# Causal masking of transposed scores in an adaLN attention and mixture-of-experts block: matmul bias replaced by a GpSimd select on the probabilities

**Profiler page.** The page is one execution under the profiler, slowest core; times in us unless marked ns, Lnnn a source line. Parts: engine busy times, 40 slices in busy tenths (PEclk is TensorE's granted clock), DMA queues, the critical chain, the costliest instruction groups (busy, mean ns, idle before and its releaser), DMA issues.

```text
span 587.6 us, 9023 instructions
## 1 busy us (share of the span) xinstructions
PE 505.5 (86%) x2734; PEld 290.6 (49%) x2735; DVE 279.7 (48%) x681; ACT 217.3 (37%) x452; POOL 164.1 (28%) x208
## 2 busy tenths in 40 slices
PE   3958697999898989989966899899999999999900
PEld 1422353456554646456344466466666666666600
DVE  5458664766688668795373362112121212112128
ACT  1320254665476546756823222222222222222200
POOL 3410011112432265237166027411111111111112
PEclk9875697999898999999977899999999999999965
DMA  8399572807362092756671013311111111111067
GB/s 292 107 127 249 133 141 50 137 5 129 43 125 37 37 189 86 92 159 241 211 247 53 21 54 123 103 45 37 53 40 50 44 45 45 45 45 45 27 204 242
DMA packets 45991, 61.09 MB, mean 104 GB/s; under 512 B 5024, under 2 KB 35940, under 8 KB 45960
## 3 DMA queue, kind: packets, MB, share of 16 engines
q1 hardware_dynamic: 42168, 50.29, 36.1%
q0 software_dynamic: 3792, 10.40, 5.1%
HBM read 41.54 MB, written 19.14 MB: 103 GB/s over the span
## 4 chain that ended last, share of the span: by engine, by line
PE 57%; DMA 13%; issue 9%; DVE 9%; POOL 6%; SPq 4%; ACT 2%; DVEq 0%; POOLq 0%; ACTq 0%
PE mx L858 21%; PE st L873 10%; DMA arena<-split_dram 5%; PE pv L995 5%; PE mx L951 4%; PE st L978 3%; SPq L503 3%; DMA split_dram<-arena 3%; PE pv L864 3%; PE misc L930 2%; DMA expert_dram<-arena 2%; POOL routed_dram L683 2%; PE mx L955 2%; DVE row_max L1236 1%; PE st L852 1%
## 5 line engine op out<-in xcount | busy, mean ns | idle before, releaser
L858 PE MATMUL mx<-arena 128*128 x312 | 148.5, 599 | 3.4 <-DVE arena L1165 2.8
L1236 DVE TENSOR_REDUCE row_max<-mx 128x1 f32<-128x512 f32 (+3 forms) x176 | 108.4, 637 | 47.9 <-PE mx L955 46.2
L773 ACT ACTIVATE arena<-st 128x512 f32<-128x512 f32 (+1 forms) x176 | 92.7, 555 | 57.2 <-PE st L982 54.8
L1174 DVE TENSOR_TENSOR arena<-arena,mx 128x512 f32<-128x512 f32 x39 | 26.9, 689 | 176.9 <-PE mx L858 170.0
L951 PE MATMUL mx<-arena 96*128 96x128 bf16 (+3 forms) x256 | 70.5, 334 | 24.7 <-DMA arena<-split_dram 19.5
L623 POOL DMA_INDIRECT expert_dram<-arena x39 | 37.5, 963 | 184.3 <-ACT arena L716 183.4
L858 PEld LDWEIGHTS mx<-arena 128*128 128x128 f32 x312 | 56.3, 192 | 44.8 <-issue 42.9
L873 PE MATMUL st<-arena 128*128 x312 | 73.9, 380 | 2.4 <-ACT arena L709 2.4
L873 PEld LDWEIGHTS st<-arena 128*128 128x128 f32 x312 | 59.1, 190 | 27.2 <-issue 21.2
L978 PE MATMUL st<-arena 99*128 99x512 bf16 (+3 forms) x256 | 62.6, 304 | 0.2 <-ACT arena L773 0.2
L716 ACT ACTIVATE arena<-st,arena 128x256 f32<-128x256 f32 x39 | 18.5, 475 | 108.5 <-PE st L873 92.3
(11 more groups left out here) (171 smaller groups left out, 574.7 us busy)
## 6 DMA issues: line engine op xcount, KB each, us to landing
arena<-split_dram SPq DMA_DIRECT2D x96, 128.0 KB, 6.2
arena<-w SPq DMA_DIRECT2D x24, 512.0 KB, 9.9
split_dram<-arena SPq DMA_DIRECT2D x16, 384.0 KB, 2.3
arena<-routed_dram SPq DMA_DIRECT2D x39, 129.0 KB, 2.1
arena<-expert_dram SPq DMA_DIRECT2D x16, 256.0 KB, 5.4
xs<-x SPq DMA_DIRECT2D x4, 512.0 KB, 8.4
mods<-mod_dram SPq DMA_DIRECT2D x1, 2048.0 KB, 9.3
out<-xs SPq DMA_DIRECT2D x8, 256.0 KB, 2.2
```

Source lines behind the costliest of these rows:

```text
L773: act.activation(probs[k][:, h0:h0 + nh, :], src, ACT.Exp).then_inc(exp_done, 1)
L858: ins = pe.matmul(bank[:, :], xg_cols[:, j, :], w, start=(j == 0), stop=(j == DK - 1))
L1236: dve.tensor_reduce(row_max[:, u % 2, i, h0:h0 + nh], mx[f % 2][:, 0:nh * w].rearrange("p (h s) -> p h s", h=nh), AX_X, ALU.max).then_inc( ...
```

**Starting point.**

| | us |
|---|---|
| median of 3 runs | 592.33 |
| lowest, highest | 588.95, 596.39 |
| the profiled execution: its span | 587.6 |
| busy in the span: TensorE matmul, VectorE, ScalarE, GpSimd | 505.5, 279.7, 217.3, 164.1 |
| busy from 60 to 340 us, score matmul L978 with 512 / 384 / 256 / 128 columns | 24.3, 20.0, 12.4, 6.2 |
| busy from 60 to 340 us, mask matmul L982 with 128 / 256 columns | 28.5, 8.9 |

**Task.**

```python
B, T, D, NH, E, TOP_K = 4, 512, 256, 16, 8, 2        # head width 16, expert width 512
mod = (silu(c) @ wmod).reshape(B, 6, 1, D)            # sa, ca, ga, sb, cb, gb
h = layernorm(x) * (1 + ca) + sa
q, k, v = (heads(h @ W.T) for W in (Wq, Wk, Wv))      # (B, 16, 512, 16)
att = einsum('bhtd,bhsd->bhts', q, k) / sqrt(16)
att = att + triu(full((T, T), finfo.min), k=1)        # causal: key s > query t is masked
w = softmax(att, axis=-1)
z = einsum('bhts,bhsd->bhtd', w, v)
x = x + ga * (z @ Wo.T)
h = layernorm(x) * (1 + cb) + sb
p = softmax(h @ gate_w); top 2 experts of each token
y = sum over the two: p_e * (silu(h @ w1[e]) * (h @ w3[e])) @ w2[e]
out = x + gb * y
```

**Change tried.** The matmul that adds a large negative number above the diagonal of the transposed scores (`diag`, with `causal` as weights) is no longer issued, once per score slot. After the last exponential of a key tile, GpSimd selects within the 128x128 diagonal block of each of the 4 heads in `probs` (one instruction of 128 partitions by 4x128 elements, float32, in place) and writes zero where the key is later than the query. The value matmuls of a key tile wait for this instead of for the exponential. The matmul that masks the first pass (L955) stays.

```diff
@@ pool, step list
+                elif kind == "score" and key[2] in LAST_SLOT:
+                    _, g, n = key
+                    k = LAST_SLOT.index(n)
+                    diag = probs[k][:, :, 0:P]
+                    pool.wait_ge(exp_done, SLOTS * g + n + 1)
+                    pool.affine_select(out=diag, in_=diag, compare_op=ALU.is_ge, fill=0.0, base=0,
+                                       pattern=[[0, HG], [1, P]], channel_multiplier=-1).then_inc(probs_masked, 1)
@@ pe, "score"
                     for a in range(nh):
                         h = (g % 2) * HG + h0 + a
-                        pe.matmul(st[s % ST][:, a * w:(a + 1) * w], ks[0:KB, h, k * P:(k + 1) * P],
-                                  qs[0:KB, h, k * P:T], start=(a == 0), stop=False, skip_group_check=True)
-
-                    diag = st[s % ST][:, 0:nh * w].rearrange("p (h t) -> p h t", h=nh)[:, :, 0:P]
-                    pe.matmul(diag, causal[:, :], identb[:, :].unsqueeze(1).to_broadcast([P, nh, P]),
-                              start=False, stop=True, skip_group_check=True).then_inc(st_filled, 1)
+                        ins = pe.matmul(st[s % ST][:, a * w:(a + 1) * w], ks[0:KB, h, k * P:(k + 1) * P],
+                                        qs[0:KB, h, k * P:T], start=(a == 0), stop=(a == nh - 1), skip_group_check=True)
+                    ins.then_inc(st_filled, 1)
@@ pe, "value_sum"
-                    pe.wait_ge(exp_done, SLOTS * g + LAST_SLOT[k] + 1)
+                    pe.wait_ge(probs_masked, TT * g + k + 1)
```

More of the change, by code:

```diff
@@ L369, in build @@
         exp_done = sem("exp_done")
+        probs_masked = sem("probs_masked")
         pv_done = sem("pv_done")
```

**Estimate beforehand.** The prediction took TensorE to bound the kernel from 60 to 340 us. From 592.3 us it took 17 us of TensorE's work and added 13 us of hold-ups, giving about 588 us, range 574 to 603 us.

**Effect.** The kernel now needs 1.7% more time.

| | before | after |
|---|---|---|
| median, us | 592.81 (4 runs) | 600.44 (4 runs) |
| lowest, highest | 588.95, 596.39 | 597.94, 604.83 |
| the profiled execution: its span | 587.6 | 598.6 |
| busy in the span: TensorE, VectorE, ScalarE, GpSimd | 505.5, 279.7, 217.3, 164.1 | 501.1, 283.3, 215.8, 203.2 |

The ratio is 1.0171, with a 95% interval of 1.0116 to 1.0227: the changed kernel is slower by 1.7%, and the forecast was 0.7% faster. The ratios leave out disturbed executions of either kernel, so they are not always the quotient of the medians.

The account below looks back on a forecast made before the run.

Parts of the forecast that it names:

- 14 us of TensorE on the path, and 3 us of weight loads: From 60 to 340 us, removing 176 mask matmuls saves 14 us of TensorE and an estimated 3 us of unhidden weight loads.
- One of 4x128 should take 1.0 to 1.2 us, 70 us in all: Each of 64 added GpSimd selects takes 1.0 to 1.2 us, judged from 292 ns for one of 128 columns.
- GpSimd has room, busy in two to five tenths: From 60 to 340 us GpSimd is busy in two to five tenths, so it has room for 70 us of selects.
- The masks come late, and TensorE stands, 8 us: GpSimd's in-order scatters wait for VectorE, so masks behind them delay the value matmuls and TensorE stands for 8 us.
- 5 us for the split parts: GpSimd delivers the split parts of queries and keys later; TensorE, already waiting for their stacks, loses 5 us more.
- The way to a slower kernel: GpSimd's waits hold up some 24 of 64 masks over a microsecond each; TensorE stands 30 us and more; about 606 us.

**Why the prediction was wrong.**

The forecast was 588 us: 592.3, less 17 us of TensorE's work that goes with the mask matmul, plus 13 us for what the selects hold up. Measured were 600.4 us, inside the range of 574 to 603 and within 2%, but on the other side.

**The main cause.** The removed matmul gained nothing that can be measured, and 64 selects of 0.64 us on GpSimd cost about 9 us by their length. With the matmul taken away and no select put in its place, the kernel took 589.3 us against 590.2 beside it; with the select added and the matmul kept, 599.6 against 590.2; with the change made and each select cut from 4x128 to 4x1 columns (0.2 us), 590.3 against 592.5.

**"14 us of TensorE on the path, and 3 us of weight loads": wrong, and the step that failed.** The start-to-start distances were read rightly (0.11 us for 256 columns), and the columns did go. Their removal alone was worth 1 us, at most 4 by the interval. The step took a TensorE that is busy in nine tenths for one that bounds the stretch. In the kernel before it already waited 13.1 us there for stacks of queries and keys from DRAM, and its weight loads 17.8 us for VectorE's maxima. With the matmul alone taken away these grew to 15.0 and 23.0 us and the wait for ScalarE's banks from 9.8 to 15.8 us: TensorE came sooner to transfers and reductions that came no sooner, or not by as much. In the changed kernel it was 2.4 us ahead at 214 us, and the stacks landed at 218.99 us against 218.67 before.

**What the idle time adds.** Behind such a wait the granted clock fell to 1.2 GHz for 6.8 us, and a 512-wide matmul took 0.63 us instead of 0.38. The Trainium skill says under "HAM oscillation — how this bites in real kernels" of the page "TensorE: Matmul & The Clock Gate" that a wait for a transfer lets the clock fall and that the next work starts at half rate; this trace agrees at 218 us. By the granted clock in the rows, 42 us from 60 to 300 us ran at 1.2 GHz against 21 before. Half of that is time lost where TensorE is busy, so an estimate from these two is at most some 10 us more than before. But the low-clock time alone doesn't set the kernel's time: it was 28 us with the matmul alone taken away and 30 us with selects of 4x1 columns, and neither kernel was slower than before. Dummy matmuls in three of the waits took the changed kernel from 600.4 to 592.6 us and the low-clock time back to 21 us, although they add 10 us of work. That is a cost of both kernels, though: in the kernel before they gained 6 us too (585.8 against 592.1), so the low clock behind these three waits doesn't explain the difference. How much of it the falls further on carry (259, 276 and 293 us, none of which the kernel before has) was not tried.

**"One of 4x128 should take 1.0 to 1.2 us, 70 us in all": mis-sized.** It took 0.634 us, 40.4 us in all. The 292 ns of a 128-column select were multiplied by four, but from 128 to 512 columns the time only went from 292 to 634 ns, so a good part of the short one is a fixed amount. An estimate from 4 and 512 columns (202 and 634 ns) gives 0.20 us and 0.85 ns a column.

**"GpSimd has room, busy in two to five tenths": misread.** The digits of that stretch in the page before run from 0 to 7, and four slices have 6 or 7. And room on the average wasn't what mattered, as GpSimd's other work stands in a fixed order behind the selects.

**"The masks come late, and TensorE stands, 8 us": the sum nearly right, the mechanism wrong.** The selects cost 9.4 us in medians, where 13 us had been put down in two terms; that the two are close is luck. The value matmuls' wait for them costs nothing that can be measured: with the selects done on a spare tile that nobody reads the kernel took 601.7 us, and with the value matmuls placed 0.8 of a score slot later, and the scatters ahead of the select, 601.4 us. What costs is that GpSimd is occupied. With three selects of 4x1 in place of each, 33 us of GpSimd and hardly any data, the kernel took 594.8 us against 590.5, so a part is very likely the time alone.

How it reaches TensorE is not settled. The traces show four ways:

- The loads of the stacks. A select stands between the two low parts of queries and keys that go to DRAM ahead of them; in the fourth to sixth unit these parts came about 1 us later than before. In the third unit they came hardly later, but the twelve loads behind them took 15.0 to 15.3 us from the first issue to the last landing in all six kernels with selects of 4x128, 14.1 us with three of 4x1, and 12.8 to 13.3 us in the four with one of 4x1 or none. TensorE's wait there was 7.2 us in the changed kernel, 4.35 before and 4.85 with selects of 4x1. This way goes with the length, and in this unit it is worth 2 us by these landings; why the transfers run longer isn't shown.
- The scatters of a batch in the seventh unit, at 264.6 us when their positions were ready at 257.6, behind a select and then behind weight loads; VectorE waited 2.5 us for one to land and TensorE 1.9 us behind it. With selects of 4x1 the two waits are there too (2.7 and 2.1 us), without loss on the whole, so this comes from the order and not from the length. With the scatters moved ahead of the select the kernel took 596.5 us, and with the value matmuls later as well 601.4.
- The rows of the second normalization, which stood behind a select and a scatter at 212 to 214 us and for which TensorE waited 1.5 us. With selects of 4x1 it waited 1.4 us at the same place, so the length doesn't matter here either.
- VectorE's small copies beside a select or the instruction behind it: 5 of 16 took 0.40 to 1.20 us instead of 0.17, 2.4 us more in all; none did before, and one did with selects of 4x1.

**"5 us for the split parts": direction seen, size open.** TensorE's wait for the stacks rose from 13.1 to 18.4 us from 60 to 310 us, but 1.9 us of such a rise also came with the matmul's removal alone, and with the matmul kept and the selects added the kernel was as slow with 13.6 us of it.

**The way to a slower kernel** (24 masks held up, 606 us) came closer than the sum, for another reason.

**What to carry to other kernels.**

A busy share of nine tenths doesn't say that an engine's work is worth its time: look at what the remaining tenth waits for, because freed time goes there first, and on TensorE it can come back as half clock. In a kernel whose engines walk one static order, an instruction moved to a lightly loaded engine can cost time by its length alone, even if nothing waits for the instruction itself; to find this, run it on a spare tile, and then run it short. Look also at what the transfers behind it meet: a scatter that slips behind a batch of weight loads lands later by more than it slipped. Where TensorE has waits that can't be taken away, dummy matmuls in them are worth a try.

**What the runs showed of the hardware.**

- A select of 512 float32 columns in place took 634 ns on GpSimd and one of 4 columns 202 ns. The Trainium skill, "GPSIMD Engine Reference", section 3.1, has 769 ns as measured for 512 elements of a tight loop without data-dependent branches, its best case; here the measurement is shorter, and it decides.
- A GpSimd instruction can hold up one of VectorE. In the changed kernel's timeline, first GpSimd's row and then VectorE's copy of 4 elements per partition, whose mean elsewhere is 0.17 us:

```profile
255.23 1.26 POOL L656 TENSOR_TENSOR wog<-wo_sb,mods 128x512 f32<-128x512 f32 x1
...
255.32 1.20 DVE L1325 COPY h2x<-top_w 128x4 f32<-128x4 f32 x1
```

The copy ends at 256.52 us, as GpSimd's instruction does at 256.49. Behind these copies VectorE came late to a maximum, and TensorE waited 2.4 us for it at 258.2 us. The page "SBUF — State Buffer" of the Trainium skill says in "SBUF: two separate sides" that the two engines' shared ports are an exclusive lock, held for the whole instruction, for VectorE instructions in a two-port mode or with two inputs in SBUF; the row agrees. VectorE's reductions out of PSUM were never stretched: 0.69 us at most in both kernels.
- The same twelve loads of 128 KB, issued at the same pace, took 13.2 us in one kernel and 15.3 us in another that differs only in the mask, from the first issue to the last landing.
- Ten microseconds of useless matmuls made the changed kernel 8 us shorter by the medians, and 7 us of them made the kernel before 6 us shorter.
